# New step tables, freed preparation, a reworked end of the experts and fp32r slot counts in a four-layer network

### Which function is being tuned?

```python
x = layernorm(x + rwkv6(x))        # 5 token-shift mixes with a LoRA, scan S = diag(d_t) S + k_t^T v_t, group norm, gate
x = layernorm(x + soft_experts(x)) # value product, router with prototypes, top 2 of 8 small experts
x = layernorm(x + min_gru(x))      # z and h products, h_t = (1 - z_t) h_{t-1} + z_t g(h~_t)
x = layernorm(x + moe(x))          # below
# moe: 8192 tokens, 8 experts, top 2, capacity 2048 each
topv, topi = top_k(xf @ Wr + br, 2); gates = softmax(topv)
sel  = one_hot(topi, 8).sum(1)
rank = cumsum(sel, axis=0) - sel            # the slot counts
keep = (sel > 0) & (rank < cap)             # tokens past the capacity are dropped
h    = gelu(xg @ W1 + b1)                   # xg: the rows gathered by slot
out  = h @ W2 + b2
final[token] += out * gate
```

### Which lines change?

The tables have new lags and a somewhat different order; the slots and `parts` are zeroed two rows later in SyncE's queue. The preparation on VectorE no longer waits after each step, only where a step reads an earlier one's result. In the experts TensorE transposes the finished tile g - 2 back in the middle of the up products of tile g, VectorE scales it first in its turn, and GpSimd's turns are one loop without peeled copies. The last stage has four output buffers in place of two. The five products that count slots read fp32r copies of the constant matrices, and `seen` and `chosen` are fp32r.

```diff
+OUTS = 4
+        ranking = sb("ranking", [P, 2 * P], F32R)
+        upper_exact, ones_exact = ranking[:, 0:P], ranking[:, P:2 * P]
-        seen, newly, limit = sb("seen", [P, E1]), sb("newly", [P, E1]), sb("limit", [P, SUB, E1])
+        seen, newly, limit = sb("seen", [P, E1], F32R), sb("newly", [P, E1]), sb("limit", [P, SUB, E1])
-        chosen, apart = sb("chosen", [P, 2, SUB, E0]), sb("apart", [P, SUB, E0])
+        chosen, apart = sb("chosen", [P, 2, SUB, E0], F32R), sb("apart", [P, SUB, E0])
-        y_out = sb("y_out", [P, 2, SUB, P])
+        y_out = sb("y_out", [P, OUTS, SUB, P])
...
                     for m in range(KT):
+                        if m == 2 and not (first and u <= 1):
+                            turn_back(g - 2, b)
                         past(pe, sem["act_ready"], (g - 1) * KT + m + 1)
...
-                    if not (first and u <= 1):
-                        turn_back(g - 2, b)
                     if not (first and u == 0):
                         down(g - 1, 1 - b, (u - 1) // tiles_per % 2)
...
+                    if not (first and u <= 1):
+                        gated_rows(g - 2, b, (u - 2) % tiles_turn)
                     low(g, b, 0)
                     low(g, b, 1)
                     if not (final and u == tiles_turn - 1):
                         take_tile(g + 1, 1 - b, (u + 1) % tiles_turn)
-                    if not (first and u <= 1):
-                        gated_rows(g - 2, b, (u - 2) % tiles_turn)
...
-            turns(pool, E1 // 2, turn)
+            with pool.Fori(0, E1 // 2) as pair:
+                turn(pair)
...
-                    row, s = quad * DEEP + n, n % 2
+                    row, s = quad * DEEP + n, n % OUTS
                     act.wait_ge(sem["shift_ready"], row + 1)
-                    past(act, out_stored[s], (quad * 2 + n // 2) * 16)
+                    past(act, out_stored[s], quad * (DEEP // OUTS) * 16)
...
         SP_ORDER = (
-            (MIX, 0, 0), (WKV, 7, 1), (MIX, 2, 0),
+            (WKV, 7, 3), (MIX, 0, 1), (MIX, 2, 3),
         )
         PE_ORDER = (
-            (FFN, 9, 4), (MIX, 16, 2), (FFN, 10, 4), (WKV, 1, 2), (WKV, 18, 3), (FFN, 11, 4), (WKV, 2, 2),
-            (WKV, 20, 3), (FFN, 12, 4), (MIX, 2, 1), (FFN, 13, 4), (WKV, 3, 2), (GRU, 0, 4), (WKV, 21, 3),
-            (WKV, 4, 2), (GRU, 1, 4), (MIX, 3, 1), (FFN, 0, 3), (WKV, 5, 2), (MIX, 4, 1), (FFN, 1, 3),
-            (FFN, 3, 3), (WKV, 6, 2), (MIX, 5, 1), (MIX, 6, 1), (GRU, 4, 4), (FFN, 5, 3), (WKV, 7, 2),
-            (MIX, 7, 1), (WKV, 8, 2), (WKV, 9, 2), (MIX, 8, 1), (WKV, 10, 2), (GRU, 6, 4), (MIX, 9, 1),
-            (MIX, 11, 1), (MIX, 13, 1), (WKV, 0, 1), (GRU, 9, 4),
+            (WKV, 20, 2), (FFN, 11, 3), (WKV, 2, 1), (FFN, 12, 3), (MIX, 2, 0), (FFN, 13, 3), (WKV, 3, 1),
+            (MIX, 3, 0), (WKV, 21, 2), (GRU, 0, 3), (WKV, 4, 1), (FFN, 0, 2), (GRU, 1, 3), (WKV, 5, 1),
+            (FFN, 1, 2), (MIX, 4, 0), (MIX, 5, 0), (WKV, 6, 1), (MIX, 6, 0), (FFN, 3, 2), (WKV, 7, 1),
+            (MIX, 7, 0), (FFN, 5, 2), (GRU, 4, 3), (WKV, 8, 1), (WKV, 9, 1), (MIX, 8, 0), (GRU, 6, 3),
+            (WKV, 10, 1), (MIX, 9, 0), (MIX, 11, 0), (MIX, 13, 0), (GRU, 9, 3), (WKV, 0, 0), (FFN, 9, 2),
+            (WKV, 18, 1), (MIX, 16, 0), (FFN, 10, 2), (WKV, 1, 0),
         )
...
-                    mm(few, p("upper"), picks, start=True, stop=False)
+                    mm(few, upper_exact, picks, start=True, stop=False)
                     for c in range(1, SUB):
-                        mm(few[:, c * E1:], p("ones"), picks[:, 0:(SUB - c) * E1], start=False, stop=False)
-                    mm(few, p("ones"), seen[:, :].unsqueeze(1).to_broadcast([P, SUB, E1]),
+                        mm(few[:, c * E1:], ones_exact, picks[:, 0:(SUB - c) * E1], start=False, stop=False)
+                    mm(few, ones_exact, seen[:, :].unsqueeze(1).to_broadcast([P, SUB, E1]),
...
+            def free(ins):
+                steps[0] += 1
+                ins.then_inc(sem["setup_dve"], 1)
...
-            setup(v.memset(att[:, :, :, :], 0.0))
+            free(v.memset(att[:, :, :, :], 0.0))
...
+            dve.wait_ge(sem["setup_dve"], summed)
...
+            free(v.tensor_copy(upper_exact, p("upper")))
+            free(v.tensor_copy(ones_exact, p("ones")))
...
             dve.wait_ge(sem["masks_in"], 16)
+            dve.wait_ge(sem["setup_dve"], steps[0])
```

More of the change, by code:

```diff
@@ L236, in build_network @@
             " parts_loaded0 parts_loaded1 parts_loaded2 parts_loaded3 pair_sum_ready comb_ready bn_ready mean_ready last_var_ready"
-            " last_rstd_ready shift_ready y_out_ready out_stored0 out_stored1")
+            " last_rstd_ready shift_ready y_out_ready out_stored0 out_stored1 out_stored2 out_stored3")
         buffers.pop().close()
@@ L277, in build_network @@
         parts_loaded = [sem["parts_loaded%d" % n] for n in range(DEEP)]
-        out_stored = (sem["out_stored0"], sem["out_stored1"])
+        out_stored = [sem["out_stored%d" % n] for n in range(OUTS)]
         def past(eng, signal, value):
@@ L474, in experts_pool, with turn @@
             pool.wait_ge(sem["zeroed_parts"], 16 * B)
-            def turn(pair, first, final):
+            def turn(pair):
                 for u in range(tiles_turn):
@@ L568, in last_act @@
             turns(act, B // DEEP, turn)
-            for s in range(2):
-                act.wait_ge(out_stored[s], 16 * (B // 2))
+            for s in range(OUTS):
+                act.wait_ge(out_stored[s], 16 * (B // OUTS))
         block = ctx.enter_context(nc.Block())
@@ L590, in build_network @@
+            (WKV, 10, 1), (MIX, 9, 0), (MIX, 11, 0), (MIX, 13, 0), (GRU, 9, 3), (WKV, 0, 0), (FFN, 9, 2),
+            (WKV, 18, 1), (MIX, 16, 0), (FFN, 10, 2), (WKV, 1, 0),
         )
         ACT_ORDER = (
-            (MIX, 14, 2), (FFN, 9, 4), (WKV, 19, 3), (MIX, 16, 2), (FFN, 11, 4), (WKV, 20, 3), (GRU, 0, 4),
-            (MIX, 2, 1), (WKV, 21, 3), (GRU, 1, 4), (FFN, 0, 3), (FFN, 1, 3), (FFN, 4, 3), (WKV, 7, 2),
-            (GRU, 4, 4), (WKV, 8, 2), (FFN, 6, 3), (GRU, 6, 4), (MIX, 8, 1), (WKV, 12, 2), (MIX, 10, 1),
@@ L595, in build_network @@
-            (MIX, 12, 1), (MIX, 13, 1), (PICK, 1, 4),
+            (MIX, 12, 1), (MIX, 13, 1), (PICK, 1, 4), (FFN, 9, 3), (WKV, 19, 2), (MIX, 14, 1), (MIX, 16, 1),
+            (WKV, 20, 2), (FFN, 11, 3), (MIX, 2, 0), (WKV, 21, 2), (GRU, 0, 3), (FFN, 0, 2), (GRU, 1, 3),
+            (FFN, 1, 2), (FFN, 4, 2), (WKV, 7, 1), (GRU, 4, 3), (WKV, 8, 1), (FFN, 6, 2), (GRU, 6, 3),
+            (MIX, 8, 0), (WKV, 12, 1), (MIX, 10, 0),
         )
         DVE_ORDER = (
-            (WKV, 2, 2), (FFN, 12, 4), (WKV, 21, 3), (FFN, 13, 4), (WKV, 3, 2), (WKV, 4, 2), (MIX, 3, 1),
@@ L599, in build_network @@
[L599 to L603, removed]
+            (FFN, 6, 3), (PICK, 0, 4), (WKV, 13, 2), (FFN, 8, 3), (WKV, 18, 2), (GRU, 11, 4), (WKV, 0, 1),
@@ L604, in build_network @@
+            (FFN, 10, 3), (WKV, 19, 2), (FFN, 11, 3), (GRU, 12, 4), (MIX, 0, 0), (WKV, 1, 1), (MIX, 1, 0),
+            (WKV, 21, 2), (FFN, 12, 3), (WKV, 2, 1), (MIX, 20, 1), (FFN, 13, 3), (WKV, 3, 1), (MIX, 3, 0),
+            (WKV, 4, 1), (WKV, 5, 1), (FFN, 1, 2), (GRU, 1, 3), (MIX, 4, 0), (FFN, 2, 2), (MIX, 5, 0),
+            (WKV, 6, 1), (GRU, 2, 3), (GRU, 3, 3), (WKV, 7, 1), (MIX, 6, 0), (MIX, 7, 0), (GRU, 5, 3),
+            (FFN, 4, 2), (WKV, 9, 1), (GRU, 7, 3),
         )
         POOL_ORDER = (
-            (GRU, 5, 4), (FFN, 5, 3), (MIX, 5, 1), (GRU, 10, 4), (MIX, 6, 1), (MIX, 7, 1), (MIX, 8, 1),
@@ L607, in build_network @@
-            (WKV, 13, 2), (FFN, 12, 3), (WKV, 21, 2), (GRU, 16, 4), (MIX, 4, 0), (FFN, 2, 2),
+            (WKV, 21, 2), (FFN, 12, 3), (GRU, 16, 4), (MIX, 4, 0), (MIX, 5, 0), (FFN, 2, 2), (MIX, 6, 0),
+            (GRU, 5, 3), (FFN, 5, 2), (MIX, 7, 0), (GRU, 10, 3), (WKV, 13, 1), (MIX, 8, 0),
         )
@@ L1034, in linker @@
                 return link, count
-            setup, _ = linker(sem["setup_dve"], 0)
+            setup, steps = linker(sem["setup_dve"], 0)
+            def free(ins):
+                steps[0] += 1
+                ins.then_inc(sem["setup_dve"], 1)
             v.memset(no_output[:, :], 0.0).then_inc(sem["cleared"], 1)
@@ L1040, in _ @@
             v.memset(empty_slot[:, P:P + 1], float(B * P * 2 * SUB)).then_inc(sem["cleared"], 1)
-            setup(v.memset(x_in[:, 0:1], 0.0))
-            setup(v.memset(att[:, :, :, :], 0.0))
-            setup(v.memset(att_off[:, :, :, :], 0.0))
-            setup(v.memset(state[:, :, :], 0.0))
-            dve.wait_ge(sem["params_in"], 16)
-            setup(v.tensor_copy(dest[:, :, :].rearrange("p n c -> p (n c)"), p("dest_base")))
-            setup(ts(seen[:, :], p("slot_base", 0, E1), 1.0 / P, None, ALU.mult))
@@ L1048, in _ @@
[L1048 to L1054, removed]
+            free(v.memset(x_in[:, 0:1], 0.0))
+            free(v.memset(att[:, :, :, :], 0.0))
@@ L1055, in _ @@
+            free(v.memset(att_off[:, :, :, :], 0.0))
```

(50 more changed lines are left out.)

### What does the profiler show before the change?

One profiled execution on the slowest core, in us unless ns is written; L12 is line 12 of the kernel. 1 busy time (PEld: TensorE's weight loads), 2 busy tenths in 40 slices (PEclk: granted clock), 3 DMA queues, 4 the chain that ended last, 5 costly groups with the idle time before them and its releaser, 6 DMA issues. The chain is left out here.

```text
span 1122.5 us, 23331 instructions
## 1 busy us (share of the span) xinstructions
PE 902.4 (80%) x7952; PEld 598.9 (53%) x7952; DVE 797.9 (71%) x2141; ACT 562.0 (50%) x1436; POOL 609.5 (54%) x500
## 2 busy tenths in 40 slices
PE   3678899989899999898899998774529999999400
PEld 1345555655555556565556565543317888888300
DVE  4347788798888888878988887634126777777275
ACT  0234454454463554545545545523218888888235
POOL 0124157476575584565755845634422666666685
PEclk8899999899999999899999998956559999999855
DMA  9961101101101011011011010100011233332185
GB/s 201 173 76 32 36 11 49 47 19 47 40 26 47 17 39 54 12 47 44 21 47 37 26 50 1 64 9 3 9 36 53 87 99 98 103 107 69 42 287 162
DMA packets 48466, 68.20 MB, mean 61 GB/s; under 512 B 6390, under 2 KB 31296, under 8 KB 48288
## 3 DMA queue, kind: packets, MB, share of 16 engines
q1 hardware_dynamic: 31776, 48.40, 17.6%
q0 software_dynamic: 8192, 14.97, 4.1%
q10 hardware_dynamic: 8448, 4.20, 1.2%
HBM read 31.49 MB, written 38.01 MB: 62 GB/s over the span
## 5 line engine op out<-in xcount | busy, mean ns | idle before, releaser
L482 POOL DMA_INDIRECT parts<-tile_out,tile_dest x128 | 137.3, 1073 | 95.6 <-issue 64.7
L1383 POOL DMA_INDIRECT slots_in<-x_rows,slot_scatter x128 | 139.5, 1090 | 50.2 <-issue 50.2
L1334 POOL TENSOR_TENSOR ln_rstd<-ln_var,powers 128x4 f32<-128x4 f32 x48 | 47.7, 1004 | 192.5 <-DVE ln_var L1233 180.8
L1340 POOL TENSOR_TENSOR mixed<-mixed,x_in 128x512 f32<-128x512 f32 x80 | 93.9, 1190 | 67.2 <-DVE mixed L1096 67.0
L436 DVE TENSOR_TENSOR act_low<-act_h,act_high 128x512 fp32r<-128x512 f32 x128 | 85.4, 688 | 54.3 <-ACT act_high L386 54.3
L1136 DVE COPY_PREDICATED att<-mask,wkv_banks 128x512 f32<-128x512 uint32 x112 | 81.0, 723 | 27.8 <-PE wkv_banks L757 27.1
L1334 POOL TENSOR_TENSOR rc<-rc_sq,powers 128x32 f32<-128x32 f32 x16 | 87.3, 5458 | 22.9 <-DVE rc_sq L1190 22.9
L757 PEld LDWEIGHTS wkv_banks<-recep,key 64*64 64x64 f32 x3072 | 56.9, 139 | 71.4 <-issue 69.7
L757 PE MATMUL wkv_banks<-recep,key 64*64 64x64 f32 x3072 | 69.1, 229 | 20.9 <-DVE key L1126 15.5
L386 ACT CAST act_high<-act_h 128x512 fp32r<-128x512 f32 x128 | 76.0, 623 | 0.0
L715 PE MATMUL mix<-lora,lora_bz 128*128 128x512 f32 x128 | 67.1, 628 | 1.2 <-ACT lora L898 1.2
(11 more groups left out here) (270 smaller groups left out, 2562.9 us busy)
## 6 DMA issues: line engine op xcount, KB each, us to landing
slots_in<-empty_slot SPq DMA_DIRECT2D x8, 1040.0 KB, 22.6
tile_in<-slots_in SPq DMA_DIRECT2D x32, 260.0 KB, 2.7
parts<-no_output SPq DMA_DIRECT2D x16, 512.0 KB, 3.6
part_in<-parts SPq DMA_DIRECT2D x16, 512.0 KB, 4.5
expert_par<-experts SPq DMA_DIRECT2D x8, 514.5 KB, 4.4
x_in<-x_t SPq DMA_DIRECT2D x16, 256.0 KB, 2.7
x_res<-x_t SPq DMA_DIRECT2D x16, 256.0 KB, 2.8
out_dram<-y_out ACTq DMA_DIRECT2D x16, 256.0 KB, 2.9
```

The costliest lines, as they stand in the source:

```text
L482: nc.gpsimd.indirect_dma_start(parts, bass.IndirectOffsetOnAxis(ap=tile_dest[:, u, r:r + 1], axis=0), tile_out[:, b, r, :], None, bounds_c ...
L1334: return g.tensor_tensor(out, in_, powers[:, which, 0:n], ALU.pow)
L1340: g.tensor_tensor(mixed[:, f, :], mixed[:, f, :], x_in[:, 1:T + 1], ALU.add).then_inc(sem["mixed_ready"], 1)
L1383: g.indirect_dma_start(slots_in, bass.IndirectOffsetOnAxis(ap=slot_scatter[:, n * SUB + c:n * SUB + c + 1], axis=0), x3_rows[:, n, c, :], ...
```

### How long did it take before?

| what | value |
|---|---|
| time, median of 3 runs | 1116.61 us (1114.16 to 1117.16) |
| profiled execution, its own time | 1124.32 us |
| its span | 1122.5 us |
| busy PE, DVE, ACT, POOL in the span | 902.4, 797.9, 562.0, 609.5 us |
| PE busy in 240 to 400 us (rows in flight) | 148.31 of 160 us |
| PE busy in 700 to 830 us (last rows) | 75.05 of 130 us |
| PE busy in 900 to 1000 us (experts) | 99.03 of 100 us |
| PE, DVE, ACT busy in 1070 to 1122 us (last stage) | 0.00, 37.09, 26.35 of 52 us |

### What happened to the run time?

Faster: a run takes 1.5% less time than it did.

The kernel takes 1099.69 us (1096.11 to 1102.62) against 1116.61 us, a ratio of 0.9851 with a 95% interval of 0.9818 to 0.9884: 16.9 us less. The two profiled executions lie further apart, 1122.5 and 1098.5 us in their spans, 24.0 us, since the one of before was 7.7 us slower than its median (1124.32 against 1116.61).

A forecast was written before the change was run, and what follows sets the result against it. The prediction took TensorE to bound the sixteen rows. Its terms, 8 + 7 + 3 + 3 + 2 = 23 us, less a little for overlap, gave 1095 us, 8 times in 10 between 1078 and 1112.

The forecast's parts named there:

- TensorE sets the pace of the rows in flight: Sixteen rows: TensorE, busy 148.3 of 160 us, is the limit, so only shortening its queue or filling its waits counts.
- The slot counts: Five slot-count products in each row: one pass each instead of ten passes in all saves 0.6 us a row, some 8 us.
- The wait for the WKV state: TensorE in the rows: the GRU stage's router product moves into this wait, saving 0.5 us a row, 7 us.
- the other shifts in the tables: Remaining reorderings in the engines' tables: could not be priced, counted as zero with a wide error.
- The preparation: VectorE's constants at the start: without the step-by-step waits and with memsets ahead of the parameters, about 3 us less, all on the path.
- The experts' end: GpSimd's last scatters: one loop removes the 2.08 us gap at the peeled last turn, earlier transposes give some more: 3 us.
- The last stage: ScalarE's late last row: four output buffers give back about 2 us, not more, since VectorE is nearly always busy.
- The opposite side: TensorE's slot counts ahead of the next row's first WKV product: 2 us waiting a row, 32 us, ending at 1127; slower 0.12.

### Why the time fell by 16.9 us, and where the prediction was right and wrong

The forecast was 1095 us, 21.6 us less than before, and 16.9 us less was measured: direction and range held, but by luck, because errors balanced. The main cause is two parts of about equal size. The new tables, put alone on the old kernel, take 7.7 us off (0.9931, 0.9905 to 0.9957), and the reworked experts' end with four output buffers, alone, 7.5 us (0.9933, 0.9911 to 0.9955). The fp32r slot counts alone bring 2.6 us (0.9977, 0.9953 to 1.0000) and the preparation nothing (1.0020, 0.9997 to 1.0043).

**That TensorE sets the pace of the rows in flight**, being busy 148 of 160 us, was the step that failed; 15 of the 21.6 us hung on it. The slot counts did get shorter, 1.30 to 0.70 us a row, and were priced at 8 us. With them put back on fp32 in the changed kernel the time was no longer (ratio 0.9827 to before, where the whole change has 0.9851): the 0.6 us turn into two waits behind the counts, 3.2 and 2.2 us in nine rows each. Rows in which the granted clock stayed at 1.00 took 43.3 and 43.4 us without the saving, and 42.6 to 43.4 us with it. The 2.6 us that the counts bring alone lie outside the steady rows: from the first finished row to the last it takes 647.7 us with the old tables and fp32 counts, and 641 us with fp32r.

The wait for the WKV state, priced at 7 us or 0.5 us a row, fell as foreseen from 13.8 to 1.5 us in ten rows, but the product that needs the scaled key now waits 22.2 us in ten rows. A row at a granted clock of 1.00 did become some 0.4 us shorter (43.8 to 43.4 us). But seven of eleven rows had a mean clock of 0.96, and took 44.7 to 44.9 us with the new tables, where such rows of before took 43.8 to 44.0 us. On average rows come every 44.4 us before and 44.2 us after; with each part alone 44.2 to 44.5 us. By the code the next row's products can't start before earlier results are back from VectorE, ScalarE and GpSimd; that this loop sets the spacing is argued, what the runs show is that the length of TensorE's queue alone does not. The Trainium skill's page "Perfetto Trace Analysis", section "Identifying the Most-Contended Engine", calls TensorE's matmul busy share no good measure of how close it is to its limit, and names the busy share of its weight loads as one of the measures to use instead. This case agrees: TensorE's 148.31 us of busy time in the 160 us did not make its queue the limit, and its weight loads were busy 92.76 us.

**That the other shifts in the tables count as zero** was the second wrong step: the 7.7 us of the tables lie outside the steady rows. Most of it in the traces is at the start. With all five old tables put back in the changed kernel the first row was finished (its last slot scatter) at 174.3 us instead of 170.1 us, and the last row 4.4 us later, at 815.24 instead of 810.83 us; between the two it took 640.9 and 640.8 us. With the old tables the second row's first step on VectorE waits for its input, 10.8 us in that kernel and 5.0 to 11.6 us in the four others with them, because that DMA stands behind the zeroing of the slots in SyncE's queue; steps of the first row stand behind it. The new tables zero the slots two rows later, and no trace with them shows that wait. That this shift is what makes the first row earlier is read from the traces; SyncE's table was not changed by itself.

The rest is in the last rows, when few are in flight and the order of one queue becomes latency. In the old order the last row's output products stood behind the expert products of the row before it, 6.3 us, and from its normalised rows to the first layer's result 16.2 us passed; with the new tables alone 9.5 us. Putting that order back in the one turn of the changed kernel restored the 16.0 us. Of the 6.8 us that this adds 3.6 reached the last scatter, and the ratio moved by 0.0009, or 1 us (0.9860, 0.9830 to 0.9891, against 0.9851), so what this order is worth stays open. From the first finished row to the last the new tables save 3 to 5 us where the counts are fp32, and 0 to 4 us where they are fp32r.

The drain runs in part at TensorE's lower clock: the granted clock was 0.50 in 730 to 740 us of before, 1.2 GHz of 2.4, after TensorE had been busy for 5.29 of the 10 us before, and its mean was 0.60 in 750 to 800 us. The Trainium skill's page "TensorE: Matmul & The Clock Gate", section "What's actually happening", knows just these two states, cold and warm; the traces agree, with 0.50 here and 1.00 in 249.59 to 293.35 us.

**The preparation**, priced at 3 us "all on the path", was done 4.4 us earlier and brought nothing. That it lies ahead of everything was right; that nothing would take it up was wrong. With the old tables the second row's dx waits for its input, 9.1 us with the new preparation instead of 7.2, because that DMA stands behind the zeroing of the slots. With the new tables that DMA is out of the way, but the lead of 3.8 us is lost by the fourth row: the start of the fourth row is 111.25 us with the new preparation and 111.41 us with the old. TensorE was 3.9 us ahead at 74 us and level at 91 us, and its granted clock in 82 to 86 us was 0.50, where it was 0.92 with the old preparation. That the clock takes the lead is what these two traces suggest; no run holds the clock still.

**The experts' end**, 3 us forecast, is 1.4 to 3.2 us in the traces (225.1 us from first up product to last scatter before, 223.7 us after, 221.9 us with the reworked end and the four output buffers alone), but not by the mechanism named. The gap was laid to the start of GpSimd's peeled last turn. It lies inside that turn, behind the first scatter of the 29th tile, while the turn begins with the 25th; and with the one loop it is still there, 2.29 us for 2.08. What helps, by the code, is the earlier transposes: the tile of that gap starts its scatters earlier, 1041.74 - 838.51 = 203.2 us behind the first up product before and 1020.39 - 818.51 = 201.9 us after. From the gap on GpSimd scatters without a pause, 18.6 us before and 18.5 us after, so the end moves by that alone in this pair.

**The last stage**, 2 us forecast, gives about 3 us: 53.2 to 54.4 us in the four traces with two output buffers, 50.3 and 50.6 us in those of the change and of the two reworked ends alone. The prediction held it to 2 us because VectorE is nearly always busy there; it was busy 37.09 of 52 us, and one of its waits went too. ScalarE and VectorE before, two lines of the last stage:

```profile
1102.04 1.65 ACT L562 ACTIVATE y_out<-y_rows,shift,last_rstd 128x128 f32<-128x128 f32 x4 [2.97 <-DMA out_dram<-y_out]
...
1104.15 0.69 DVE L528 TENSOR_TENSOR y_rows<-pair_sum,x_kept 128x512 f32<-128x512 f32 x1 [2.44 <-POOL pair_sum L506]
```

The trace puts VectorE's 2.44 us down to a pair sum. By the code the thirteenth row also needs the y_rows buffer of the ninth, and that row's output is what ScalarE finished at 1103.69 us, 2.97 us late for want of a stored output buffer; the thirteenth row's own sum had ended at 1101.52 us. Two output buffers thus held VectorE too, through the y_rows buffers that ScalarE reads, and the 2.4 us come on top of ScalarE's lag at the end. With the reworked ends alone the two stretches are 3.2 and 2.6 us shorter than in the trace of before, 5.8 us together, within the interval of the 7.5 us measured (5.0 to 9.9 us).

The opposite side named in the prediction was a product put ahead of data that isn't there, the counts ahead of the next row's first WKV product, at 2 us a row. No such wait stands behind the counts, but one of that size did come elsewhere: the product that waits 2.2 us a row for the scaled key, with the new tables alone as well (22.6 us in ten rows). It did not make the rows longer on average, which again says that waits of TensorE are not the time here.

### What carries over to other kernels?

In a software pipeline over several engines, measure the spacing of the rows before pricing a saving on the busiest engine, and compare rows at the same granted clock; here the saving became a wait. Price changed tables in the fill and the drain as well, where the order of one queue is latency, and change one engine's table only together with those that wait for it: one swapped pair cost 3.8 us a row here. Measure a fill or a drain from finished row to finished row, since an instruction's place in the turn moves with the tables. A lead won at the start can be lost at the next DMA queue or change of clock, so look for it at the first finished row: the preparation's 3.8 us were gone by then, while the tables' 4.3 us there were still 4.4 us at the last row.

### What did the runs show of the hardware?

The first seven executions of before that were timed beside the experiments spread from 1116.17 to 1127.69 us on one chip, so two single traces can differ by more than the change: here 24.0 us for 16.9. Where the granted clock falls in the fill moves with small things: it was 0.50 and 0.65 in 82 to 90 us of one kernel, and 0.92 and 1.00 there in another that differs only in the preparation (dx at 13.36 and 17.13 us), which in turn had 0.53 and 0.60 in 14 to 30 us. How much longer a row with such a fall is differs between the two kernels: in the trace of before rows at a mean clock of 0.96 took 43.8 to 44.0 us and those at 1.00 43.8 to 44.3 us, in the changed kernel 44.7 to 44.9 us and 42.6 to 43.4 us. Most of GpSimd's indirect scatters at the experts' end follow each other every 1.28 us, with one gap of 2.1 to 2.3 us in the last group of tiles, whether its loop is peeled or not.
